# A Mamba and mixture-of-experts kernel: preparation of the first scan unit in the head, turned copies left out, router logits from stationary weights

## What was changed

Four things are changed together. The class `Units` now holds the tiles, semaphores and steps of a unit's preparation, and the head interleaves those of unit 0 with its own work on pair 1; the softplus of unit 0 is done over 1536 columns at once. The turned copy xct is gone: both orientations are projected from xc, and the projection is turned when it is copied out of PSUM; the blocked and turned copies of the activations are written by ScalarE straight from the convolution's result by further SiLU instructions. The order of kinds is 2, 0, 1, and orders in the queues of the head are new; several tiles of the head lie in the memory of the scan. In the tail, the logits are computed with the router's weights stationary (`LR`, 4 rows by 512 tokens), copied to SBUF and turned to tokens by small products (`LG`) behind the first expert product.

```diff
@@ preparation of a unit, as methods used by head and scan
+KINDS = (2, 0, 1)
+XD = ((0, 2, 1, 3), (0, 1, 2, 3))
+def turned_from(t):
+    return t.rearrange("p (j k w) -> p k w j", k=BLK, w=HW)
+def turned_to(t):
+    return t.rearrange("p (k w j) -> p k w j", k=BLK, w=HW)
+class Units:
...
+        self.zs, self.ez = flat["y0"][:, 0:ROUNDS * BANK], flat["y0"][:, ROUNDS * BANK:]
+        self.lnz = flat["y1"][:, 0:ROUNDS * BANK]
+        self.dup = (ys["y1"], sb("dup", [P, CG, L]))
...
@@ head, memory
-        xt = sb("xt", [P, 2, NC, L])
-        xn = sb("xn", [P, 2, NC, L])
+        xt = (ys["y0"], ys["y1"])
+        xn = (m.dup[1], sb("xn", [P, NC, L]))
-        xct = sb("xct", [P, KIND, L])
-        xb = sb("xb", [P, 2, L])
+        xb = (ys["y01"][:], m.dtut[:, 1].rearrange("p k c -> p (k c)")[:, 0:L])
@@ head, SyncE
+            store_u(0, 2)
+            store_u(0, 0)
+            store_z(0, 0, TT)
+            store_xd(0, 0)
+            sp.wait_ge(ub_out[0], 16 * 2)
+            load_u(sp, d, keep, shared, 0, "flat")
+            sp.wait_ge(xd_out[0], 16)
+            load_rows(sp, d, keep, shared, 0)
+            store_u(0, 1)
+            for at in range(1, PROJ):
+                store_xd(0, at)
+            store_u(1, 2)
+            store_u(1, 0)
+            store_u(1, 1)
+            store_z(1, 0, TT // 2)
+            store_xd(1, 0)
...
+            m.double(sp, 0, range(CG))
+            store_z(1, TT // 2, TT)
@@ head, TensorE
+            def x_proj(pair, ats):
+                pe.wait_ge(weights_in["wx"], 16)
+                bufs = [big_for("P", pair, at) for at in ats]
+                for q in halves():
+                    for at, buf in zip(ats, bufs):
+                        o, b = XD[pair][at] // 2, XD[pair][at] % 2
+                        pe.wait_ge(xc_ready, KIND * pair + 2 + b)
+                        pe.matmul(buf[:, q], wx[:, 2 * o], xc[:, b, q], start=True, stop=False)
+                    for at, buf in zip(ats, bufs):
+                        o, b = XD[pair][at] // 2, XD[pair][at] % 2
+                        rest_rows = slice(b * HALF, (b + 1) * HALF)
+                        mm = pe.matmul(buf[:, q], wx[rest_rows, 2 * o + 1], xc[rest_rows, 2, q], start=False, stop=True)
...
             in_proj_z(0, range(4, TT))
-            in_proj_x(1)
-            x_proj(0, range(0, 2))
-            in_proj_z(1, range(0, 4))
-            x_proj(0, range(2, PROJ))
-            in_proj_z(1, range(4, TT))
-            x_proj(1, range(PROJ))
+            x_proj(0, (0,))
+            in_proj_x(1, (2,))
+            pe.wait_ge(shared["kept_in"], 16 * len(KEPT))
+            m.chunk(pe, 0, "Z", 0)
+            in_proj_x(1, (0,))
+            m.chunk(pe, 0, "Z", 1)
+            in_proj_x(1, (1,))
+            m.chunk(pe, 0, "Z", 2)
+            x_proj(0, (1,))
+            m.chunk(pe, 0, "Z", 3)
+            x_proj(0, (2,))
+            m.chunk(pe, 0, "BT", 0)
+            x_proj(0, (3,))
+            for i in range(4):
+                m.chunk(pe, 0, "UT", i)
+                in_proj_z(1, range(i, i + 1))
+            x_proj(1, (0, 1))
+            in_proj_z(1, range(4, 5))
+            m.chunk(pe, 0, "DUP", 0)
+            x_proj(1, (2, 3))
+            m.chunk(pe, 0, "DUP", 1)
+            in_proj_z(1, range(5, 6))
+            m.chunk(pe, 0, "DUP", 2)
+            in_proj_z(1, range(6, 7))
+            m.chunk(pe, 0, "DUP", 3)
+            in_proj_z(1, range(7, TT))
@@ head, ScalarE
+                nc.scalar.activation(xc[:, kind], acc[:, kind], ACT.Silu, bias=bias).then_inc(xc_ready, 1)
+                need(act, ub_out[0], 16 * i)
+                nc.scalar.activation(xb[0].rearrange("p (k j) -> p k j", k=BLK), by_block(acc[:, kind]),
+                                     ACT.Silu, bias=bias).then_inc(xb_ready, 1)
+                need(act, ub_out[1], 16 * i)
+                nc.scalar.activation(turned_to(xb[1]), turned_from(acc[:, kind]), ACT.Silu, bias=bias).then_inc(xb_ready, 1)
...
+                if o:
+                    nc.scalar.copy(turned_to(dst[0:3 * PR]), turned_from(src[0:3 * PR]))
+                    nc.scalar.copy(dst[3 * PR:P].rearrange("p (w h) -> p w h", w=HW),
+                                   src[3 * PR:P, :].rearrange("p (h w) -> p w h", h=HW)).then_inc(xd_taken, 1)
...
+            take_xd(0, 0)
             silu_conv(0, 1)
+            fill_xpad(1, 2)
+            for b in range(2, BATCH):
+                act.wait_ge(xt_out[b], 16)
+            act.wait_ge(xn_ready, BATCH)
+            m.take_chunk(act, 0, "Z", 0)
+            fill_xpad(1, 0)
+            m.take_chunk(act, 0, "Z", 1)
+            fill_xpad(1, 1)
+            m.take_chunk(act, 0, "Z", 2)
             take_xd(0, 1)
+            m.take_chunk(act, 0, "Z", 3)
+            for part in range(3):
+                m.exponent(act, 0, part)
+            act.wait_ge(m.exp_ready, 1)
+            nc.scalar.activation(m.lnz, m.ez, ACT.Ln, bias=1.0).then_inc(m.ln_ready, ROUNDS)
...
+            silu_z(1, range(7, TT))
+            act.wait_ge(turned, NC * BATCH)
+            m.build_rows(act, 0, 2, 0, 2 * BLK)
@@ head, VectorE
+            convolve(dve, 0, 1, range(8))
             normalise(2)
             normalise(3)
-            convolve(dve, 0, 2, range(4, 9))
-            convolve(dve, 1, 0)
-            convolve(dve, 1, 1)
-            convolve(dve, 1, 2)
+            convolve(dve, 0, 1, range(8, 9))
+            dve.wait_ge(shared["kept_in"], 16 * len(KEPT))
+            nc.vector.tensor_scalar(m.amin[:], keep["apar"][:], LOG_MAX, None, ALU.min).then_inc(m.amin_ready, 1)
+            nc.vector.tensor_reduce(m.dsum[:], keep["dpar"][:], AX_X, ALU.add).then_inc(m.dsum_ready, 1)
+            for kind in KINDS:
+                convolve(dve, 1, kind)
+            lnz, zs, ez, wz = m.lnz, m.zs, m.ez, m.wz
+            dve.wait_ge(m.w_ready, 1)
+            dve.wait_ge(m.ln_ready, ROUNDS)
+            nc.vector.scalar_tensor_tensor(lnz, wz, -1.0, lnz, ALU.add, ALU.subtract).then_inc(m.short_ready, ROUNDS)
...
+            m.times_u(dve, 0)
@@ head, GpSimd
             nc.gpsimd.memset(xpad[:], 0.0).then_inc(borders, 1)
-            for pair in range(PAIRS):
-                for kind in range(KIND):
-                    pool.wait_ge(xc_ready, pair * KIND + kind + 1)
-                    need(pool, xd_done, PROJ * pair)
-                    nc.gpsimd.tensor_copy(xct[:, kind].rearrange("p (w h) -> p h w", w=HW),
-                                          xc[:, kind].rearrange("p (h w) -> p h w", h=HW)).then_inc(xct_ready, 1)
...
+            pool.wait_ge(shared["kept_in"], 16 * len(KEPT))
+            pool.wait_ge(turned, NC * BATCH)
+            for piece in range(2):
+                m.build_d(pool, nc.gpsimd.tensor_tensor, 0, piece)
@@ tail
-            steps += [("LG", b + 1), ("F1", b + 1, 0)] if nxt else []
+            steps += [("LR", b + 1), ("F1", b + 1, 0), ("LG", b + 1)] if nxt else []
...
+            def logit_rows(b):
+                pe.wait_ge(xn_ready, b + 1)
+                buf = small_of("LR", b)
+                for c in range(NC):
+                    for k, q in enumerate(halves()):
+                        mm = pe.matmul(buf[k * PR:k * PR + EXPERTS], wr[:, c], xn[:, b % 2, c, q], start=(c == 0), stop=(c == NC - 1))
+                mm.then_inc(lr_done, 1)
             def logits(b):
-                pe.wait_ge(xn_ready, b + 1)
+                pe.wait_ge(small_taken, little.index(("LR", b)) + 1)
                 for t in range(TT):
-                    for c in range(NC):
-                        mm = pe.matmul(stat[:, 64 + t * EXPERTS:64 + (t + 1) * EXPERTS], xn[:, b % 2, c, t * P:(t + 1) * P], wr[:, c],
-                                       start=(c == 0), stop=(c == NC - 1))
+                    k, at = t // (TT // 2), t % (TT // 2) * P
+                    mine = slice(k * PR, k * PR + EXPERTS)
+                    mm = pe.matmul(stat[:, 64 + t * EXPERTS:64 + (t + 1) * EXPERTS], lrow[mine, at:at + P], eye[mine, mine],
+                                   start=True, stop=True)
...
```

More of the change, by code:

```diff
@@ L130, in head @@
+def head(nc, d, keep, keep_from, ys, m, shared):
     with ExitStack() as ctx:
@@ L211, in head, with xd @@
-        for pair in range(PAIRS):
-            for kind in range(KIND):
-                emptied[use_x(pair, kind)] = (xpad_ready, pair * KIND + kind + 1)
-            for k in range(PROJ):
-                emptied[use_p(pair, k)] = (xd_taken, xd(pair, k) + 1)
+        def xd(pair, at):
+            return pair * PROJ + at
+        order = [("T", b, c) for b in range(3) for c in range(NC)] + [("X", 0, kind) for kind in KINDS]
+        order += [("T", 3, c) for c in range(NC)] + [("P", 0, 0)] + [("X", 1, kind) for kind in KINDS]
@@ L217, in _, with big_of, emptied, store_z @@
+        order += [("P", 0, at) for at in range(1, PROJ)] + [("P", 1, at) for at in range(PROJ)]
+        def big_of(*use):
+            return big[order.index(use) % 2]
+        def emptied(use):
```

(73 more changed lines are left out.)

454 lines of the change are left out of this document (220 added, 234 removed).

## The program it belongs to

```python
# block 0: selective scan in four directions
xz = x @ in_proj_w.T
xh, z = jnp.split(xz, 2, axis=-1)                  # 192 channels each
xc = silu(depthwise_conv_3x3(xh) + conv_b)
x_flat = xc.reshape(B, DI, L)                       # L = 1024 tokens
x_t = jnp.transpose(xc, (0, 1, 3, 2)).reshape(B, DI, L)
xs = x_flat, x_t and both reversed                  # K = 4 directions
x_dbl = jnp.einsum('bkdl,kcd->bkcl', xs, x_proj_w)
dts, Bs, Cs = jnp.split(x_dbl, [R, R + N], axis=2)  # R = 24, N = 16
dts = softplus(jnp.einsum('bkrl,kdr->bkdl', dts, dt_projs_w) + dt_projs_b)
h = h * jnp.exp(d_t * As) + (d_t * u_t) * B_t       # per token
y = sum over n of h * C_t, plus Ds * xs
y = y of the four directions, turned back and added
y = layernorm(y) * g + b
x = x + (y * silu(z)) @ out_proj_w.T
# block 1: mixture of experts, 4 experts, the best 2
logits = jnp.einsum('bsc,ec->bse', xt, router_w) + router_b
probs = softmax(logits); combine = top 2 of probs, normalised
hmid = gelu(jnp.einsum('bsc,ehc->bseh', xt, fc1_w) + fc1_b)
out = jnp.einsum('bseh,ech->bsc', hmid * combine, fc2_w) + combine @ fc2_b
x = x + out
```

## Baseline

| | |
|---|---|
| median of 3 runs | 1742.99 us (1727.37 to 1746.87) |
| profiled execution | 1741.23 us, its span 1739.2 us |
| PE busy | 1408.3 us (81%) |
| DVE busy | 1268.6 us (73%) |
| ACT busy | 983.4 us (57%) |
| POOL busy | 1094.1 us (63%) |
| granted TensorE clock, mean | 0.91 |

### Profiler output for the unedited kernel

One profiled execution on the slowest core, in us unless ns is written; L12 is line 12 of the kernel. 1 busy time (PEld: TensorE's weight loads), 2 busy tenths in 40 slices (PEclk: granted clock), 3 DMA queues, 4 the chain that ended last, 5 costly groups with the idle time before them and its releaser, 6 DMA issues. The chain is left out here.

```text
span 1739.2 us, 66737 instructions
## 1 busy us (share of the span) xinstructions
PE 1408.3 (81%) x30536; PEld 866.9 (50%) x30536; DVE 1268.6 (73%) x1082; ACT 983.4 (57%) x1900; POOL 1094.1 (63%) x346
## 2 busy tenths in 40 slices
PE   7798467886977879787697887778868759989998
PEld 5643254554644545455464554545545325635565
DVE  4893149899797898978889898797999884352311
ACT  3323377777777778676787777767776221211212
POOL 0144039998988889888798898988989840020000
PEclk8996559999999999999999999999999977867989
DMA  9225033333322333323243332333323350100101
GB/s 324 112 119 217 12 72 88 98 86 87 99 73 82 103 82 104 93 63 85 69 116 92 84 101 74 92 86 88 86 82 82 123 224 1 53 20 4 69 28 46
DMA packets 59463, 157.39 MB, mean 90 GB/s; under 512 B 17046, under 2 KB 25750, under 8 KB 58672
## 3 DMA queue, kind: packets, MB, share of 16 engines
q1 hardware_dynamic: 59184, 153.13, 29.6%
HBM read 104.86 MB, written 35.65 MB: 81 GB/s over the span
## 5 line engine op out<-in xcount | busy, mean ns | idle before, releaser
L962 POOL TENSOR_TENSOR s_h<-s_h,s_crow 128x2048 f32<-128x2048 f32 (+1 forms) x256 | 879.9, 3467 | 172.0 <-DVE s_h L930 171.9
L930 DVE TENSOR_TENSOR_SCAN s_h<-s_a,s_pb 128x1024 f32<-128x1024 f32 x384 | 864.6, 2277 | 153.8 <-PE s_py L757 79.5
L734 PE MATMUL s_pb<-k_area,s_dtut 64*64 64x64 f32 x24576 | 472.6, 225 | 207.6 <-DVE s_h L930 163.9
L734 PEld LDWEIGHTS s_pb<-k_area,s_dtut 64*64 64x64 f32 x24576 | 426.9, 138 | 405.7 <-DVE s_h L930 232.6
L838 ACT ACTIVATE s_a<-s_dup,s_aneg 128x1024 f32<-128x1024 f32 x384 | 437.4, 1140 | 54.7 <-DVE s_h L930 54.6
L757 PE MATMUL s_py<-s_h,k_eye 64*64 64x512 f32 x3072 | 424.1, 607 | 28.1 <-ACT y_y L844 15.6
L822 ACT ACTIVATE k_area<-k_mask,s_bt 128x64 f32<-128x64 f32 x1024 | 281.4, 337 | 0.0
L622 POOL TENSOR_TENSOR k_area<-s_bt,k_mask 128x2048 f32<-128x2048 f32 x32 | 139.2, 4351 | 31.4 <-ACT s_bt L797 31.4
L757 PEld LDWEIGHTS s_py<-s_h,k_eye 64*64 64x64 f32 x3072 | 90.9, 137 | 40.2 <-issue 16.0
L1303 POOL TENSOR_TENSOR t_gated<-t_yt,t_sz 128x256 f32<-128x256 f32 x16 | 13.2, 822 | 118.4 <-DVE t_yt L1349 118.4
L814 ACT ACTIVATE s_pm<-y_y 128x512 f32<-128x512 f32 x48 | 28.6, 596 | 103.9 <-DVE y_y L906 103.8
(11 more groups left out here) (158 smaller groups left out, 1374.6 us busy)
## 6 DMA issues: line engine op xcount, KB each, us to landing
s_crow<-scratch_xd SPq DMA_DIRECT2D x256, 256.0 KB, 4.1
s_dup<-s_dup SPq DMA_DIRECT2D x48, 256.0 KB, 3.6
k_area<-in_x_dram SPq DMA_DIRECT2D x4, 1536.0 KB, 8.5
scratch_xt<-h_xt SPq DMA_DIRECT2D x4, 1536.0 KB, 10.7
scratch_ub<-h_xb SPq DMA_DIRECT2D x12, 512.0 KB, 2.6
y_y<-scratch_y SPq DMA_DIRECT2D x4, 1536.0 KB, 11.1
k_area<-scratch_xt SPq DMA_DIRECT2D x4, 1536.0 KB, 9.0
out_dram<-t_out SPq DMA_DIRECT2D x32, 192.0 KB, 1.9
```

Of the source, the lines that this page charges most:

```text
L734: mm = pe.matmul(pb[par * HALF:(par + 1) * HALF, step % 2, r * BANK + blk:(r + 1) * BANK:BLK], dtut[here, u % 2, blk, g * HALF:(g + 1) * H ...
L930: nc.vector.tensor_tensor_scan(h[:, step % (TRIPLES * CG), f], a[:, step % RING, f], pb[:, step % 2, f], 0.0, ALU.mult, ALU.add).then_inc( ...
L962: nc.gpsimd.tensor_tensor(here, here, c.unsqueeze(1).broadcast_to([P, groups.stop - groups.start, L]), ALU.mult).then_inc(hc_ready, 1)
```

## Expected

The prediction took the head's chain from pair 1's convolutions through half-clock projections to the first scan as the bound, with scans unchanged: 1743 - 34 (head) + 3 (tail) = 1712 us, 1692 to 1731 in 8 of 10.

## Timing with the edit

New time over old: 0.9615, so faster.

The changed kernel took 1684.63 us (median of 4 runs, 1658.62 to 1699.92), the kernel before 1744.93 us in the same comparison. The ratio is 0.9615, 95% interval 0.9536 to 0.9694: faster by 3.9%. In a second comparison of the unchanged pair it was 0.968 (0.9601 to 0.9759), 1675.26 us against 1740.94. The medians are over all executions, while ratios and their intervals are over the fast ones alone (those over 1.5% above the fastest of their kernel are left out), so a ratio is not the quotient of the two medians beside it.

A forecast was written before the change was run, and what follows sets the result against it.

The forecast's parts named there:

- the term of the half clock: Head, after pair 1's last convolution: TensorE runs the projections at half clock as before, 2.07 us a pair, 33 us.
- four gate tiles at half clock: Head, interleaved with pair 1's projections: four gate tiles, 8.07 us at the full clock, take 16 us at half.
- a clock that comes back part of the way: Head, pair 1's projections: a partly recovered TensorE clock wins up to 12 us more; 34 us taken instead of 30.
- The last convolution: Head: pair 1's last tap ends at 149 us, where before it ended at 144.0.
- the wait for the input projection: Head: pair 1's first convolution waits for 24 matmuls, 6.3 us, plus the copy; about 5 us lost.
- The tail: Tail logits: 48 wide matmuls cost 27 us, 64 narrow ones 11, against 32.4 before; booked as 3 us lost.
- the scans would not change: Between head and tail: the scans, over 1,190 us, keep their instructions, so nothing is expected there.
- most of the preparation would find room beside pair 1's convolutions: Head: most of the first unit's preparation uses batch 0 and moves beside the convolutions of pair 1.
- the way to slower: Head queue: a waiting delta chunk holds pair 1's input projection, convolutions shift 20 us or more, 1748 us; slower by over 1%: 0.03.

## Afterwards

### Why the prediction was wrong: the direction was right, the term of the half clock was not

The kernel became 3.2 to 3.9% faster in two comparisons (ratios 0.968 and 0.9615, intervals 0.9601 to 0.9759 and 0.9536 to 0.9694), some 50 to 57 us by its parts; the prediction gave 1712 us with 1692 to 1731 and 31 us won, and the time was 1684.63 against 1744.93.

**The main cause of what was measured** is that the first scan starts 53.4 us earlier, at 185.7 us and not at 239.1, while the scans take as long as before (1138.6 us and 1138.7 in these two traces; 1126 to 1152 over all). In a second trace of the changed kernel it starts at 187.2. By the fourth scan 5.4 us are given back, since TensorE then waits for the next unit's rows, and the lead is 48.0 us. With the first unit's preparation put back alone, to the start of the scan block, the first scan came at 205.2 us and the kernel took 1699.32 us, ratio 0.9823. That splits the 53.4 us:

- 19.5 us are the move. The preparation's stand-alone stretch of 42.1 us shrinks to 2.6, and the head pays 20.0 for it (it ends at 183.1 us in place of 163.1).
- 14.4 us are the preparation's new form, shown by the length of the stretch alone (56.5 us before, 42.1 with the same work in the new form at the same place). ScalarE builds 16 mask rows and not 48 ahead of the first scan, 3.9 us and not 11.55, and softplus goes over 1536 columns at once and not in three rounds of an alternation between two engines. By the traces about 7.6 of the 14.4 are the mask rows and 6.9 come from softplus, which now runs while u is being turned; neither was undone by itself.
- 19.5 us are a head that ends sooner even without the move: 163.1 us and not 182.6. Of these, 10.7 have come up by the last SiLU of pair 1 (133.4 and not 144.1) and 8.8 behind it, in the projections and their stores.

The three parts come from one trace each, and the first scan differs by 1.5 us between two traces of the same kernel.

**The step that failed: the projections at half clock.** The prediction took pair 1's last projections at 2.07 us a pair of records, 33 us, and four gate tiles at half clock, 16 us, and so the first scan at 209. Measured: the records ran at 2.4 GHz (granted clock 1.00 from 152 to 178.6 us), 1.12 us a pair, and all the work of TensorE behind the last SiLU took 26 us (152.2 to 178.6) and not 52. These 26 us are more than the 23 by which the first scan came earlier than forecast; the rest is a start 3 us later (152.2 and not 149). The prediction named the right cause, that TensorE had idled ahead of this phase, and took the idle time over unchanged into a kernel that fills it; it left up to 12 us open for a clock that comes back part of the way and booked 4. In the kernel before, TensorE had idled 6.7 us ahead of the projections (0.04 us busy from 138.6 to 145.3). With nine matmuls that nobody reads put in there, and nothing else changed, the same 32 records ran at 2.4 GHz, in 17 us and not in 32. In the changed kernel the same thing is done by useful work: transposes of u and gate tiles run up to 151.4 us, and the granted clock, at 0.50 from 141 to 147, was back at 1.00 from 148. The Trainium skill, "TensorE: Matmul & The Clock Gate", Part 1, says that the clock is throttled by default and that activity releases it; the changed kernel's trace agrees, 5.84 us busy of the 6 from 141 to 147 and the full clock from 148. The kernel before does not: 32 us of unbroken projections at 1.2 GHz did not bring the clock back (granted 0.50 throughout), so a phase that begins low need not recover, and what makes the difference is open.

**A second part of the same step: products that share the array.** Two batches' products of 64 rows each are now issued next to each other, and four records took 1.13 us together; in the kernel before, one after the other, two took 1.12 at the full clock. So the term was too large by that too: half the time of these products, some 4 us in the four projections at the full clock.

**The last convolution: a right term by a wrong way.** The forecast had the last tap at 149 us and so the last SiLU at about 150. The SiLU came at 151.0, but the last tap had ended at 127.9. Two things were missed, and that they cancelled is luck. GpSimd's copies had stretched VectorE (48 taps of 1607 ns in the mean before, 1285 after), so that the convolutions ended 16 us sooner without them. The 5 us that the prediction took for the wait for the input projection did not come: the first tap of pair 1 came at 94.2 us, and at 95.8 before. And ScalarE, which took over the copies as SiLUs of 2.1 us each beside the preparation's work (18.3 us busy of the 20 from 120 to 140), became the engine that set the order. With half of the copies' work put back into the changed kernel, the last tap came 13.3 us later (6.9 from the copies, 6.5 because the last taps then fell beside GpSimd's work on the B rows), but the first scan only 5.0, and these 5.0 came from TensorE at half clock for longer; the last SiLU stood 13.1 us behind the last tap. So in the changed kernel the copies' hold on VectorE would be off the path. In the kernel before it was on the path: the last SiLU followed the last tap by 0.1 us, and TensorE waited 6.67 us for it. With the preparation put back out of the head, the last SiLU came 10.7 us sooner than before, and with the copies put back there too it again followed the last tap by 0.1 us.

**The copies also held the store queue.** With the projections at 2.4 GHz in the old kernel, about 15 us quicker, the first scan came only 6.8 us earlier, since SyncE stored the projections behind six copies made in turn by GpSimd, and ScalarE waited 13.46 us for its buffer. The change takes away three limits of the head at once: the late taps, the half clock and the store queue. The clock by itself was worth 6.8 us. How the rest of the 19.5 us divides between the earlier taps and the queue was not tested by undoing either.

**The tail: a small term, priced too high.** The prediction priced a wide product with 4 stationary columns like one with 128, 0.56 us, and had the tail lose 3 us. Measured with the tail's part alone: ratio 0.9977 (0.994 to 1.0014), 4 us won, not clear of nothing, so the sign is not shown. The 12 records of a batch's rows of logits took 2.74 us, 0.23 each, in traces where 12 with 128 columns took 5.42, 0.45 each: the two token halves go to different output rows and run side by side, with a mean of 592 ns for one. The logits cost 19.4 us and not 32.4. The Trainium skill, "TensorEngine Tiling (Array Packing)", Key Properties, states that tiles operate independently and can run in parallel; the trace agrees, for these and for the 64-row products above. The saving in these lines and in the expert products behind them is some 20 us, and in that trace the output projection took 16 us more, 88 and not 72, by the clock it was granted. It took 61 and 72 us in two traces with the old logits, and 72 in four and 88 in two with the new. Whether the new logits bring on the long course was not tested.

**Where it was right:** that the scans would not change (it spoke of over 1,190 us; from the first to the last it was 1138.7), that most of the preparation would find room beside pair 1's convolutions, and that the way to slower, a queue in which a delta chunk holds pair 1's input projection, was worth asking for. It happened on a small scale: the first chunk waited 2.59 us for its rows, and no tap waited for it.

### What to carry to other kernels

The clock that a phase shows can be the outcome of a wait ahead of it; before pricing moved work at that level, look at what the engine will be doing just before it, and try the phase with the gap filled. When a stretch stands alone between two barriers, price what remains of it after the move, not only what the host stage grows by: here 39.5 us went and 20 came back. And when two limits end at nearly the same time (a slow clock, a store queue), removing one shows little: here 15 us less of projections moved the first scan by 6.8. An engine's own lead counts only from where the next wait ends: of the 53.4 us at the first scan, 48.0 were left at the fourth.

### What the runs showed of the hardware that was not expected

- GpSimd work beside VectorE stretches VectorE's float32 instructions: eight multiply-add taps over 1024 columns took 10.53 us alone, 15.30 to 15.54 beside the old copies, 16.34 beside the ones put back, 17.00 beside GpSimd's products. A tap with a single input went from 0.75 us to 2.52. One softplus instruction with two inputs over 1536 columns went from 1.76 us to 4.99 beside GpSimd's products. The Trainium skill, "GPSIMD Engine Reference", section 1, says that GpSimd shares its SBUF interfaces with VectorE, with contention for instructions in a two-port mode or with two SBUF inputs; the taps of two inputs agree.
- TensorE stayed at 1.2 GHz through 32 us of projections that kept it busy (granted clock 0.50), and the same records stayed at 2.4 GHz for 17 us when they began there. In the tail of the kernel before, the clock fell without an idle engine: a pair of the output projection took 1.12 us up to 1438, then 14 records of one column took 1.72 us, and from 1441 a pair took 2.07 (granted clock 0.51 from 1440 to 1457, TensorE busy for all 17 us). In the changed kernel's first trace the clock was at 0.50 from 1365 to 1425 throughout, and the phase took 88 us and not 72.
- ScalarE's SiLU with a blocked or turned access cost 2.05 to 2.20 us, against 1.14 in order; the copies out of PSUM with a turned access cost 1.0, like those in order.
